# PSUM banks handed out by earliest emptied, scores 16 steps ahead, and a group's maxima moved one step

## The diff under test

The rings go. `bank_units` now walks the list once and gives each new use the bank whose last use is emptied at the earliest place in the list; the pool is all eight banks, in and outside attention. `EMPTIED_BY` names the step that empties a use when that is not the step itself. `s1` runs 16 steps ahead of `s2` instead of 14, so the attention part opens two steps earlier, and what is woven in at negative t is moved two steps back with it. The `mx` work of a group comes 3 and 4 steps after the step of its last `s1` instead of 2 and 3 (the first group's stays at its ninth `s1`). No computation is added or dropped.

```diff
--- before.py
+++ after.py
@@ -47,7 +47,9 @@
 PER_PAIR = 4
 PER_GROUP = 2 * GROUP
 NS = 2 * GROUPS * PER_GROUP
-AHEAD = 14
+AHEAD = 16
+
+OPENING = AHEAD - 14
 BLOCKS = NS // GROUP
 MX_RING = 2
 W_RING = 3
@@ -98,7 +100,7 @@
         at = attention_steps(layer)
         for more in (first_half_rest(layer), ADA_AT[layer], WEIGHTS_AT[layer], early_half(layer)):
             for t, step in more:
-                at[t].append(step)
+                at[t - OPENING if t < 0 else t].append(step)
         steps.append(("attention", layer))
         for t in range(-AHEAD, NS + 8):
             steps += at[t]
@@ -202,7 +204,7 @@
             if s == PER_GROUP:
                 at[t] += [(kind, layer, 0) for kind in ("mx", "mx_hi", "mx_lo", "mx_out")]
             elif s > PER_GROUP and s % PER_GROUP == PER_GROUP - 1:
-                for off, kind in zip((2, 2, 3, 3), ("mx", "mx_hi", "mx_lo", "mx_out")):
+                for off, kind in zip((3, 3, 4, 4), ("mx", "mx_hi", "mx_lo", "mx_out")):
                     at[t + off].append((kind, layer, s // PER_GROUP))
     for n in range(BLOCKS):
         for a in range(2):
@@ -243,45 +245,38 @@
 
 
 NBANK = 8
-S1_BANKS, S2_BANKS, PV_BANK, LIN_BANKS = (0, 1, 2), (3, 4), 5, (6, 7)
-WIDE_BANKS = (6, 7, 0, 1, 2, 3, 4)
 BANK = {}
+EMPTIED_BY = {"v": "v_out", "qk": "qk_out", "fc1": "fc1_out", "mx": "mx_lo", "ot": "o_norm", "pv": "o_out", "proj": "x1", "fc2": "x2",
+              "tr": "mod", "tro": "tro_lo"}
 
 
 def bank_units():
-    had = [0] * NBANK
-    turn = {}
-
-    def add(ring, *unit):
-        n = turn.get(ring, 0)
-        turn[ring] = n + 1
-        b = ring[n % len(ring)]
+    had, emptied = [0] * NBANK, list(range(-NBANK, 0))
+    at = {s: n for n, s in enumerate(STEPS)}
+
+    def add(unit, n, by):
+        b = min(range(NBANK), key=lambda k: emptied[k])
+        assert emptied[b] < n <= at[by]
         BANK[unit] = (b, had[b])
         had[b] += 1
-
-    lin = WIDE_BANKS
-    for s in STEPS:
-        if s[0] == "attention":
-            lin = LIN_BANKS
-        elif s[0] == "attention_end":
-            lin = WIDE_BANKS
-        elif s[0] in ("s1", "mx"):
-            add(S1_BANKS, *s)
-        elif s[0] == "s2":
-            add(S2_BANKS, *s)
-        elif s[0] == "pv" and s[2] % 2 == 0 and s[3] == 0:
-            add((PV_BANK,), "pv", s[1], s[2] // 2)
-        elif s[0] == "tr":
-            add(lin, "tr_main", *s[1:])
-            add(lin, "tr_tail", *s[1:])
-        elif s[0] == "tro":
-            add(lin, "tro_main", *s[1:])
-            add(lin, "tro_tail", *s[1:])
-        elif s[0] == "fc2":
-            if s[3] == 0:
-                add(lin, *s[:3])
-        elif s[0] in ("qk", "sel", "v", "proj", "fc1", "ot", "ada_row", "ada_t", "ada_gate"):
-            add(lin, *s)
+        emptied[b] = at[by]
+
+    for n, s in enumerate(STEPS):
+        kind, args = s[0], s[1:]
+        if kind == "pv":
+            layer, block, a = args
+            if block % 2 == 0 and a == 0:
+                add(("pv", layer, block // 2), n, ("o_out", layer, block // 2))
+        elif kind in ("tr", "tro"):
+            for part in ("_main", "_tail"):
+                add((kind + part,) + args, n, (EMPTIED_BY[kind],) + args)
+        elif kind == "fc2":
+            if args[2] == 0:
+                add(s[:3], n, ("x2",) + args[:2])
+        elif kind in EMPTIED_BY:
+            add(s, n, (EMPTIED_BY[kind],) + args)
+        elif kind in ("s1", "s2", "sel", "ada_row", "ada_t", "ada_gate"):
+            add(s, n, s)
 
 
 bank_units()
@@ -721,14 +716,15 @@
                             taken_out(pe, "s2", layer, t)
                         if kk == 0:
                             bank_to_fill(pe, "pv", layer, g)
-                    ps = ps_bank[PV_BANK]
+                    bank = BANK["pv", layer, g][0]
+                    ps = ps_bank[bank]
                     for j in range(GROUP):
                         c0 = VW * (GROUP * (g % GROUPS) + j)
                         last = mm(ps[32 * j:32 * (j + 1), 0:HALF], v_sb[:, 2 * kk + a, c0:c0 + 32],
                                   probs[:, n % 2, j, HALF * a:HALF * (a + 1)],
                                   start=(kk == 0 and a == 0), stop=(kk == 1 and a == 1))
                     if a:
-                        last.then_inc(bank_done[PV_BANK] if kk else pv_half, 1)
+                        last.then_inc(bank_done[bank] if kk else pv_half, 1)
                 elif kind == "ot":
                     layer, g = args
                     taken_out(pe, "pv", layer, g)
```

## The program it belongs to

```
mod = silu(c) @ W_ada + b_ada                  # shift, scale, gate for both halves
h = layernorm(x) * (1 + scale) + shift
q, k, v = h @ W_qkv                            # 16 heads, 18 wide
o = softmax(q @ k.T * 18**-0.5) @ v            # 512 x 512 scores per head
x = x + gate * (o @ W_proj + b)
h = layernorm(x) * (1 + scale2) + shift2
x = x + gate2 * (gelu(h @ W_fc1 + b) @ W_fc2 + b2)   # 1152 hidden channels
```

## Where the time went without the edit

| | |
|---|---|
| time, median of 3 runs | 301.67 us (300.7 to 322.11) |
| time of the profiled execution | 300.79 us |
| its span on the slowest core | 299.0 us (cores 296.8 to 299.0) |
| PE busy | 258.0 us, 86% |
| DVE busy | 179.2 us, 60% |
| ACT busy | 152.2 us, 51% |
| DVE maxima (L1068), 128 of them | 83.9 us, 684 ns each |
| ACT exponentials (L896), 128 | 73.1 us, 591 ns each |
| share of PE in the chain that ended last | 59% (DVE 13%, issue 11%, ACT 9%) |

### Its profile

How to read it: one execution, slowest core, us unless ns; L and a number is a source line. 1 busy time by engine, 2 the same in 40 slices (tenths; PEclk the granted TensorE clock), 3 DMA queues, 4 the chain that set the end, 5 groups by cost and what they waited for, 6 DMA issues and landing times.

```text
span 299.0 us, 5579 instructions; the slowest of 8 cores (296.8 to 299.0 us)
## 1 busy us (share of the span) xinstructions
PE 258.0 (86%) x2003; PEld 200.5 (67%) x2003; DVE 179.2 (60%) x387; ACT 152.2 (51%) x295; POOL 99.5 (33%) x87
## 2 busy tenths in 40 slices
PE   0619879999999997988899887999999997979896
PEld 0219756856556574877799874786666665868895
DVE  6183658776566875227556566678777795047341
ACT  7143542586577557661133461268877567561220
POOL 5200007959746802002230003829970001003120
PEclk9999999999999999999999999799999999999999
DMA  6974003355425103000000000055000000000101
GB/s 127 274 162 129 3 0 89 84 142 140 139 63 107 41 12 87 3 0 0 2 0 2 0 0 3 1 140 161 23 2 1 3 1 4 2 0 2 39 0 42
DMA packets 11594, 15.20 MB, mean 51 GB/s; under 512 B 3168, under 2 KB 8772, under 8 KB 11568
## 3 DMA queue, kind: packets, MB, share of 16 engines
q1 hardware_dynamic: 11568, 14.85, 19.1%
HBM read 14.12 MB, written 0.59 MB: 49 GB/s over the span
## 4 chain that ended last, share of the span: by engine, by line
PE 59%; DVE 13%; issue 11%; ACT 9%; DMA 3%; POOL 2%; SPq 1%; ACTq 0%; DVEq 0%; POOLq 0%
PE ps L585 15%; PE ps L709 10%; PE ps L691 7%; PE ps L727 6%; PE ps L773 6%; DVE mx L1068 4%; PE ps L628 3%; PE ps L670 2%; ACT probs L896 2%; PE ps L586 2%; DMA probs<-L_cond_b_ada 2%; PE ps L671 2%; ACT hf L837 2%; PE ps L607 2%; POOL hid L1224 1%
## 5 line engine op out<-in xcount | busy, mean ns | idle before, releaser
L1068 DVE TENSOR_REDUCE mx<-ps 128x1 f32<-128x512 f32 x128 | 83.9, 684 | 32.6 <-PE ps L691 32.3
L896 ACT ACTIVATE probs<-ps 128x512 f32<-128x512 f32 x128 | 73.1, 591 | 38.0 <-PE ps L709 36.5
L709 PE MATMUL ps<-q_stack,k_stack 128*128 128x256 f32 x256 | 57.0, 308 | 4.8 <-ACT probs L896 2.8
L691 PE MATMUL ps<-k_stack,q_stack 128*128 128x512 f32 x128 | 52.6, 419 | 2.2 <-ACT k_stack L861 0.8
L709 PEld LDWEIGHTS ps<-q_stack,k_stack 128*128 128x128 f32 x256 | 39.8, 189 | 20.9 <-ACT probs L896 8.8
L727 PE MATMUL ps<-probs,v_sb 128*32 128x256 f32 x512 | 34.3, 385 | 1.6 <-ACT probs L896 1.6
L585 PE MATMUL ps<-hpost,w_fc 128*128 128x256 f32 x216 | 31.8, 288 | 1.6 <-DVE hpost L1036 1.6
L585 PEld LDWEIGHTS ps<-hpost,w_fc 128*128 128x128 f32 x216 | 28.3, 191 | 4.6 <-issue 2.5
L773 PE MATMUL ps<-w_fc,hid 128*128 128x288 f32 x216 | 30.4, 297 | 0.0
L691 PEld LDWEIGHTS ps<-k_stack,q_stack 128*128 128x128 f32 x128 | 24.2, 190 | 8.0 <-DVE mx L1068 3.9
L773 PEld LDWEIGHTS ps<-w_fc,hid 128*128 128x128 f32 x216 | 29.1, 188 | 0.0
(11 more groups left out here) (138 smaller groups left out, 398.6 us busy)
## 6 DMA issues: line engine op xcount, KB each, us to landing
w_stage<-L_cond_W_fc SPq DMA_DIRECT2D x4, 576.0 KB
w_stage<-L_cond_fc_w SPq DMA_DIRECT2D x4, 576.0 KB
uf<-L_cond_ada_w SPq DMA_DIRECT2D x3, 576.0 KB
probs<-L_cond_W_ada SPq DMA_DIRECT2D x2, 576.0 KB
q_stack<-hid SPq DMA_DIRECT2D x64, 2.0 KB
w_stage<-L_cond_W_qkv SPq DMA_DIRECT2D x2, 432.0 KB
residual<-x SPq DMA_DIRECT2D x2, 288.0 KB, 5.6
uf<-L_cond_W_ada SPq DMA_DIRECT2D x1, 576.0 KB
```

The costliest lines, as they stand in the source:

```text
L691: mm(ps[:, :], q_stack[:, i, p, q0:q0 + P], k_stack[:, p, :], start=True, stop=True).then_inc(done, 1)
L709: last = mm(ps[:, HALF * a:HALF * (a + 1)], k_stack[:, p, P * kt:P * (kt + 1)], q_stack[:, i, p, :], start=True, stop=True)
L896: fn(probs[:, n % 2, t % GROUP, :], ps[:, :], ACT.Exp, scale=SCALE).then_inc(free, 1)
L1068: v.tensor_reduce(mx[:, G % MX_RING, qt, 2 * pp + i:2 * pp + i + 1], ps[:, :], AX.X, ALU.max, negate=True).then_inc(free, 1)
```

## Measured

With the change the kernel takes 289.96 us (median of 4 runs, 289.73 to 290.68) against 301.19 us for the kernel before, timed beside it. In a few runs of some kernels (322.11 us is one of the four of the kernel before) the cores of one die show a lower clock and the time is some per cent longer; the ratios leave these out, the medians do not.

What follows compares the result with a forecast made beforehand. PE was taken to set the pace in attention's body, leaving only holes at the ends to fill. Gains of 1.2 + 0.5 + 1.4 + 0.4 = 3.5 us off 301.2 us gave 297.7 us, range 293.5 to 301.5 us.

Steps and rivals of the forecast that it cites:

- PE is busy for all of 10 us in the body, so the change can give nothing there: Attention body, 60 to 70 us: PE busy all 10.00 us and its work unchanged, so the change gives nothing there.
- Waits for a bank are small, 2.8 and 0.7 us: PE's waits for a bank proper, 2.8 and 0.7 us: the pool may remove some 0.4 us of them.
- The openings: Start of each attention part: eight banks let PE reach the projections at once; 1.2 us for layer 1, 0.5 for layer 0.
- The two added scores and the longer slack for the maxima: End of each attention part: scores end two steps sooner, maxima have six steps' slack instead of five; 0.7 us per layer.
- The rival, the list's order being unlike the order in time,: Exponentials' scores get banks DVE empties late; 128 steps wait 0.05 us each, adding 6.4 us: 304 us; no chance of its own.

## Afterwards

### Why the prediction was wrong

The prediction had the sign right and the size a third of the measured one: 297.7 us with a range from 293.5 us, against 289.96 us.

**The main cause.** In the kernel before PE stood behind banks that were not yet emptied, and the shared pool, filled by earliest emptied, took that away. With the pool alone, and the scores 14 steps ahead as before, the kernel took 291.49 us against 301.45 us: 10.0 us, nine tenths of the whole. The schedule's part of the change alone, with the rings kept, took 302.38 us. Most of it is the exponentials' scores: two banks of their own again, in the kernel after, cost 5.8 us (295.76 us; 5.4 us by the ratios), and weight loads then waited 9.1 us for ACT's exponentials. Three banks of their own again for the maxima's scores cost 4.1 us (294.02 us; 3.6 us by the ratios), and weight loads then waited 6.8 us for DVE's maxima; up to 1.5 us of that is a fall of the granted clock, which came back on seven of the eight cores with these banks.

The traces show where each kernel spent this time. The table takes the cores on which the granted clock held throughout; they agree to within 0.1 us. "Opening" is from the first of the maxima's scores (in layer 1 from the last projection matmul ahead of them) to the first of the exponentials' scores, "body" from there to the last of them.

| us | opening 0 | body 0 | opening 1 | body 1 | sum |
|---|---|---|---|---|---|
| before | 12.0 | 76.3 | 13.5 | 68.8 | 170.6 |
| the whole change | 11.4 | 72.8 | 12.3 | 64.1 | 160.6 |
| pool alone | 11.4 | 73.2 | 12.3 | 64.8 | 161.7 |
| schedule alone, with the rings | 13.2 | 75.9 | 14.7 | 66.6 | 170.4 |
| whole, exponentials' scores with two banks of their own | 11.4 | 75.5 | 12.3 | 67.0 | 166.2 |
| the same with three | 11.4 | 73.3 | 12.3 | 64.7 | 161.7 |
| whole, maxima's scores with three of their own (one core) | 12.9 | 71.9 | 14.0 | 63.2 | 162.0 |
| plain ring of seven, scores 14 ahead | 11.6 | 75.7 | 12.6 | 67.7 | 167.6 |

**"PE is busy for all of 10 us in the body, so the change can give nothing there": this step failed.** It was the largest term, set to zero. The bodies of the two attention parts shrank from 76.3 to 72.8 us and from 68.8 to 64.2 us, 8.1 us together, and 7.1 us of it with the pool alone. In layer 1's middle, where the PE row read 9.86 of 10 us, eight steps took 7.87 us before (209.38 to 217.25) and 7.06 us after (203.95 to 211.01). A listed matmul of 256 columns lasts 0.28 us, but the list shows such matmuls following each other every 0.12 us; two `s2` matmuls in a row are listed as 0.40 us. A pause of up to 0.16 us between matmuls (0.28 - 0.12) hides under such a tail, and the row stays full: in one place a weight load stood idle for 0.31 us behind ACT, the `s2` behind it came 0.62 us after the one before instead of 0.46 us, and PE is listed with no gap. Over the span PE's busy time fell by 9.7 us with the number of matmuls unchanged and its idle time within 0.5 us. The Trainium skill's page Perfetto Trace Analysis, section Identifying the Most-Contended Engine, says that matmul busy share is no good measure of how near the engine is to its best, and points to the share of peak arithmetic and the weight loads' busy share instead. The trace agrees: in the window 60 to 70 us, at 10.00 us of PE, loads were busy for 5.99 us before and 6.36 us after.

**"Waits for a bank are small, 2.8 and 0.7 us": this step failed for the same reason.** Those are the waits of the matmuls, counted only where no other matmul's tail covers them. Each wait sits at the weight load ahead of the matmul, and there the exponentials' scores waited 8.8 us for ACT in 19 places and the maxima's scores 3.9 us for DVE in 9, with 1.2 us more for the maxima's transposes in the same ring. I gave the pool 0.4 us for it; the exponentials' banks alone were worth 5.4 to 5.8 us.

**The openings: mechanism and size right for the banks, the clock's share underrated.** I had 0.5 us for layer 0 and 1.2 us for layer 1; on the slowest core 0.6 and 2.7 us were gained. PE did stand behind the row maxima with three banks, and with more it ran on to the projections. With three banks of their own put back, the openings lengthened from 11.4 to 13.0 us and from 12.3 to 15.5 us. The cores of the kernel before on which the clock held gained 1.2 us in the opening of layer 1, as I had it, though that it fits so closely is partly luck, since I had taken a third of 3.57 us of idle and slow-clock time as a guess. The cores on which the clock fell gained 1.5 us more, and they are the slowest. I had priced the fall at 0.66 + 1.02 us but hardly counted on getting it back; with the pool it is gone from all eight cores.

**The two added scores and the longer slack for the maxima: right in size, 1.1 us where I had 1.4 us, but not as I had it.** I had counted a gain at the end of each attention part alone. With the pool, 16 steps ahead took 289.96 us and 14 ahead 291.49 us, and their ratios to the kernel before have overlapping intervals. The traces part them, since all eight cores agree to 0.1 us: the bodies are 0.4 and 0.7 us shorter with 16 ahead and the openings the same, so the added scores gave nothing in the opening. It is the difference of two larger things. In layer 1, 16 ahead runs the last 32 steps in 33.4 us (218.67 to 252.08) against 34.7 us at 14 ahead (217.52 to 252.26), but the first eight in 9.5 us (187.91 to 197.44) against 8.4 us (187.46 to 195.81). With the rings the same schedule gained 2.6 us in the bodies and lost 2.4 us in the openings, and the kernel was no faster (302.38 us; ratio 1.0036, 1.0013 to 1.0059), since the added scores queue behind the same three banks.

**The rival, the list's order being unlike the order in time,** would have cost up to 6.4 us. It did not happen with the choice by earliest emptied, but it is real: with a plain ring of seven banks dealt in turn, the kernel took 297.68 us, and one score stood for 1.37 us behind a transpose's bank. Sharing alone gave 3.2 us. The choice, with perhaps the eighth bank that this ring left out, gave the other 6 us or so.

### What to carry to other kernels

On TensorE look for small waits at the weight loads, not at the matmuls: a busy row of 9.86 of 10 us covered a tenth of lost pace (eight steps in 7.87 us, and in 7.06 us without the waits). Where a static list fixes the order, deal PSUM banks by which is emptied earliest in that list, over all of them, and not in rings by purpose: here a ring of two cost over 5 us behind its reader, three of their own recovered most of that, and a plain ring over all uses brought new waits behind slow ones. More lead for a producer is not enough while its banks are what holds it: with the rings the opening lost what the body gained. And compare cores before giving a gain to one cause: where the slowest core also ran through a slow stretch of the clock, 1.5 us of its gain came from there.

### What the runs showed of the hardware

TensorE's granted clock fell in the kernels that kept three banks for the maxima's scores and in no other: on three cores of eight in the kernel before, on two with the schedule changed and the rings kept, on seven with those three banks put back, and on none of the 40 cores of the other five profiled kernels. In the kernel before it read 0.50 in 188 to 190 us on the slowest core, the lower of the levels of 1.2 and 2.4 GHz; readings between, such as 0.83, or 0.72 in 182 to 188 us with the three banks put back, are means over time at both. The fall came mostly in the opening of layer 1's attention, and on two cores with the three banks put back, and one with the schedule changed and the rings kept, at 54 to 60 us, early in layer 0's. In the case of the 0.72 the engine had been idle for 1.79 of the 6 us ahead of it (busy 4.21). With the pool, PE was idle for longer in one such window (3.57 of 6 us busy in 182 to 188 us), and the clock stayed at 1.00. What decides between them the runs do not show. What a fall costs they do: in the kernel before, the opening of layer 1 took 15.0 us on the cores with it and 13.5 us on those without, 1.5 us.
